# Last gate piece split on VectorE, four slots for w3, expert output biases gathered instead of multiplied

## The diff under test

Three things. GpSimd no longer makes the remainders of the last gate piece; VectorE makes them between its normalising passes, and the orders of VectorE, ScalarE and TensorE at the start are rearranged. w3 has four slots, filled as tiles ahead need them. The gates' transposes, the bias stack and its matmul go; GpSimd gathers each token's two bias rows, and VectorE adds them and the shared bias. Three of the memsets at the start go with the stack.

```diff
+            def last_low(k):
+                dve.wait_ge(S["w_high_ready"], k + 1)
+                V.tensor_tensor(proj(w_low)[:, k, I + E - LAST_COLS:], wg_last[:, k, :],
+                                proj(w_high)[:, k, I + E - LAST_COLS:].bitcast(F32), ALU.subtract
+                                ).then_inc(S["last_split"], 1)
...
+            def normalise(t):
+                V.tensor_scalar(xn[:, t, :], x_tiles(t, t + 1)[:, 0, :], mv[:, t, 0:1], ln[:, 1, t:t + 1], ALU.subtract,
+                                ALU.mult).then_inc(S["xn_ready"], 1)
+
+            for t in range(HALF):
+                row_stats(t)
+            row_scales(0)
             normalise(0)
-            for t in range(HALF):
+            last_low(0)
+            normalise(1)
+            last_low(1)
+            last_low(2)
+            transposed_low(0)
+            last_low(3)
+            normalise(2)
+            normalise(3)
+            transposed_low(1)
+            for t in range(2):
+                row_stats(HALF + t)
+            for t in range(2, HALF):
                 transposed_low(t)
-            normalise(1)
+            for t in range(2, HALF):
+                row_stats(HALF + t)
+            row_scales(1)
+            for t in range(HALF, NT):
+                normalise(t)
             for t in range(HALF, NT):
                 transposed_low(t)
...
# GpSimd
-            pool.memset(gates[:, :, E:E + 1], 1.0).then_inc(S["const_ready"], 1)
-            pool.memset(gateT[:].bitcast(F32), 0.0).then_inc(S["const_ready"], 1)
-            pool.memset(b3_stack[:].bitcast(F32), 0.0).then_inc(S["const_ready"], 1)
...
-            for k in range(HC):
-                pool.wait_ge(S["w_high_ready"], k + 1)
-                pool.tensor_tensor(proj(w_low)[:, k, I + E - LAST_COLS:], wg_last[:, k, :],
-                                   proj(w_high)[:, k, I + E - LAST_COLS:].bitcast(F32), ALU.subtract
-                                   ).then_inc(S["w_split"], 1)
+            pool.wait_ge(S["xn_ready"], NT)
             for c in range(LAST):
                 low_piece(wg_raw, c, HC + c + 1)
...
+            def gather_bias(t):
+                for k in range(TOP_K):
+                    pool.indirect_dma_start(
+                        out=bk[k][:, t % 2, :], out_offset=None, in_=expert_b3,
+                        in_offset=bass.IndirectOffsetOnAxis(ap=expert_k[k][:, t:t + 1], axis=0)
+                    ).then_inc(bk_loaded[t % 2], 16)
+
+            pool.wait_ge(S["w12_free"], 1)
+            for t in range(2):
+                gather_bias(t)
             pool.wait_ge(S["all_y_stored"], 1)
...
+                if t >= 2:
+                    gather_bias(t)
...
# ScalarE
             for t in range(HALF):
                 transposed_high(t)
-            ln_root(1)
-            silu_gate()
             act.wait_ge(gate_w_loaded[0], 16)
             high_piece(wg_raw, 0)
-            while unit[0] < HALF - 1:
+            ln_root(1)
+            for n in range(2):
                 silu_gate()
             for t in range(HALF, NT):
                 transposed_high(t)
-            silu_gate()
+            for n in range(2):
+                silu_gate()
...
# TensorE
-            for t in range(HALF):
+            for t in range(2):
                 transpose_rows(t)
             for n, (t, c) in enumerate(GATE_UNITS):
+                if n == 1:
+                    for later in range(2, HALF):
+                        transpose_rows(later)
                 if n == HALF:
                     for later in range(HALF, NT):
                         transpose_rows(later)
...
-                if n == NT + HALF + 1:
-                    pe.wait_ge(S["gates_ready"], 1)
-                    for q in range(NT):
-                        ins = TE.transpose(bank[6 + q // 4][0:E + 1, (q % 4) * P:(q % 4 + 1) * P], gates[:, q, :], ident[:])
-                    ins.then_inc(S["gateT_psum"], 1)
...
-                TE.matmul(dst[:], gateT[:, rows], b3_stack[:], start=True, stop=False)
...
# w3
-        w3 = sb("w3", [P, 2, H])
+        w3 = sb("w3", [P, 4, H])
...
                     sp.wait_ge(S["y_psum"], j - 1)
-                    next_w3(experts[j], j % 2, experts[j - 2])
+                    if j + 2 < FULL:
+                        next_w3(experts[j + 2], (j + 2) % 4, experts[j - 2])
...
# VectorE, per output tile
             def mix_experts(t):
 
                 b = t % 2
-                dve.wait_ge(yk_loaded[b], 16 * TOP_K * (t // 2 + 1))
-                dve.wait_ge(S["z_psum"], t + 1)
+                dve.wait_ge(bk_loaded[b], 16 * TOP_K * (t // 2 + 1))
                 if t >= 1:
                     dve.wait_ge(S["g_ready"], t)
-                step(V.scalar_tensor_tensor(mix, yk[0][:, b, :], val[0][:, t:t + 1], bank[Z_BANKS[b]][:], ALU.mult, ALU.add))
-                V.scalar_tensor_tensor(mix, yk[1][:, b, :], val[1][:, t:t + 1], mix, ALU.mult,
-                                       ALU.add).then_inc(S["mix_ready"], 1)
+                else:
+                    dve.wait_ge(S["b3_loaded"], 16)
+                step(V.scalar_tensor_tensor(mix, bk[0][:, b, :], val[0][:, t:t + 1], sb3_all[:], ALU.mult, ALU.add))
+                step(V.scalar_tensor_tensor(mix, bk[1][:, b, :], val[1][:, t:t + 1], mix, ALU.mult, ALU.add))
+                dve.wait_ge(yk_loaded[b], 16 * TOP_K * (t // 2 + 1))
+                step(V.scalar_tensor_tensor(mix, yk[0][:, b, :], val[0][:, t:t + 1], mix, ALU.mult, ALU.add))
+                step(V.scalar_tensor_tensor(mix, yk[1][:, b, :], val[1][:, t:t + 1], mix, ALU.mult, ALU.add))
+                dve.wait_ge(S["z_psum"], t + 1)
+                V.tensor_tensor(mix, mix, bank[Z_BANKS[b]][:], ALU.add).then_inc(S["mix_ready"], 1)
```

More of the change, by code:

```diff
@@ L56, in gated_block_kernel @@
     HALF = NT // 2
-    GATE_SPLITS = HC + NP_ - 1
+    GATE_HIGHS, GATE_SPLITS = HC + NP_ - 1, NP_ - 1
     BITS = 31
     ROUNDS = 5
-    STACKED = [slice(32 * n, 32 * n + E + 1) for n in range(3)]
-    STACK = 64 + E + 1
     X_PARTS = ((0, 2), (2, HALF), (HALF, NT))
@@ L108, in gated_block_kernel @@
         sb12 = sb("sb12", [P, 2 * SC])
-        b3_stack = sb("b3_stack", [STACK, H], F32R)
+        sb3_all = sb("sb3_all", [P, H])
         rb_all = sb("rb_all", [P, 2, E])
@@ L136, in gated_block_kernel @@
         shT, shT_low = overlay([("shT", [P, SC, T], F32)], [("shT_low", [P, SC, T], F32R)])
-        gateT = sb("gateT", [STACK, T], F32R)
         ident = sb("ident", [P, P])
@@ L168, in gated_block_kernel @@
         val = [sb(f"val{k}", [P, NT]) for k in range(TOP_K)]
-        gates = sb("gates", [P, NT, E + 1])
+        expert_k = [sb(f"expert_k{k}", [P, NT], I32) for k in range(TOP_K)]
         rank_e = sb("rank_e", [P, E])
@@ L226, in gated_block_kernel @@
         ssil = y_sb
-        b3_all = y_sb[0:E + 1, 1, :]
         xg_slots = [xg[:, 0, :], xg[:, 1, :], xg_more[:, 0, :], xg_more[:, 1, :]]
@@ L231, in gated_block_kernel @@
         yk = [xg, xgT]
+        bk = [w12[:, :, k * H:(k + 1) * H] for k in range(TOP_K)]
         o_sb = y_sb
@@ L235, in gated_block_kernel @@
             up_w_loaded0 up_w_loaded1 up_w_loaded2 shared_loaded down_w_loaded0 down_w_loaded1 down_w_loaded2 down_w_loaded3
-            ln_var ln_root xn_ready xn_stored xnT_psum xnT_high_ready xnT_split w_high_ready w_split
+            ln_var ln_root xn_ready xn_stored xnT_psum xnT_high_ready xnT_split w_high_ready w_split last_split
             sw12_high_ready sw12_split wd_high_ready wd_split
             logits_ready exp_in exp_out picks_ready
-            rank_ready gates_ready gateT_psum gateT_high_ready gateT_ready b3_high_ready b3_split z_high_ready z_split lists_ready b12_loaded one_tile_ready tile_b12_psum tile_b12_ready list_zeroed list_scattered list_loaded
+            rank_ready z_high_ready z_split lists_ready b12_loaded one_tile_ready tile_b12_psum tile_b12_ready list_zeroed list_scattered list_loaded
             gate_psum s_ready mag_ready thr_ready0 thr_ready1 act_counted0 act_counted1 bad_ready0 bad_ready1
@@ L242, in gated_block_kernel @@
             shared_psum ssil_ready shT_ready
-            w12_loaded0 w12_loaded1 w12_loaded2 w12_loaded3 w3_loaded0 w3_loaded1 xg_loaded0 xg_loaded1 xg_loaded2 xg_loaded3 xgT_psum xgT_ready
-            h_psum sil_ready hT_ready y_psum y_ready y_stored0 y_stored1 all_y_stored y_zero y_zeroed
-            up_psum su_ready sdT_psum sdT_high_ready sdT_split down_psum z_psum yk_loaded0 yk_loaded1
+            w12_loaded0 w12_loaded1 w12_loaded2 w12_loaded3 w3_loaded0 w3_loaded1 w3_loaded2 w3_loaded3 xg_loaded0 xg_loaded1 xg_loaded2 xg_loaded3 xgT_psum xgT_ready
+            h_psum sil_ready hT_ready y_psum y_ready y_stored0 y_stored1 all_y_stored y_zero y_zeroed w12_free
+            up_psum su_ready sdT_psum sdT_high_ready sdT_split down_psum z_psum yk_loaded0 yk_loaded1 bk_loaded0 bk_loaded1
             x_again0 x_again1 mix_ready g_ready o_ready out_stored0 out_stored1 dve_step""".split()
```

(99 more changed lines are left out.)

## What the kernel has to compute

```python
def _L0_attn_ref(x, w_gate, w_up, w_down):
    s = silu(einsum('bsh,ih->bsi', x, w_gate))
    _, idx = top_k(-abs(s), int(0.5 * I))          # the smaller half of each row
    s = s with s[rows, idx] = 0
    s = s * einsum('bsh,ih->bsi', x, w_up)
    return einsum('bsi,hi->bsh', s, w_down)

def _L0_ffn_ref(x, ...):
    scores = softmax(xt @ router_w + router_b) + router_bias
    # 2 of 4 groups are kept, then 2 of 16 experts; gate[t, e] = scores there, 0 elsewhere
    for each expert e:
        h = silu(xt @ w1 + b1) * (xt @ w2 + b2)
        y = y + gate[:, e, None] * (h @ w3 + b3)
    z = silu(xt @ sw1 + sb1) * (xt @ sw2 + sb2) @ sw3 + sb3
    return y + z

xn = layernorm(x)                                  # 1024 tokens x 512
out = x + _L0_attn_ref(xn, ...) * silu(_L0_ffn_ref(xn, ...))   # I = 1376, all float32
```

## Baseline

| | before |
|---|---|
| median of 3 runs | 301.63 us (301.45 to 301.85) |
| profiled execution | 302.72 us |
| its span | 300.9 us |
| TensorE busy | 290.7 us (97%) |
| TensorE weight loads | 245.7 us (82%) |
| VectorE busy | 203.5 us (68%) |
| ScalarE busy | 139.6 us (46%) |
| GpSimd busy | 67.7 us (22%) |
| granted TensorE clock | 1.0 (share of full speed) |

### Its profile

One profiled execution on the slowest core, in us unless ns is written; L12 is line 12 of the kernel. 1 busy time (PEld: TensorE's weight loads), 2 busy tenths in 40 slices (PEclk: granted clock), 3 DMA queues, 4 the chain that ended last, 5 costly groups with the idle time before them and its releaser, 6 DMA issues.

```text
span 300.9 us, 4311 instructions
## 1 busy us (share of the span) xinstructions
PE 290.7 (97%) x1545; PEld 245.7 (82%) x1545; DVE 203.5 (68%) x445; ACT 139.6 (46%) x226; POOL 67.7 (22%) x72
## 2 busy tenths in 40 slices
PE   4899999999999999999999999899999999999995
PEld 4798888888788888888889888788788888888885
DVE  4974188899989998977776997733657523541532
ACT  1557464498496210676677455556813220211200
POOL 5509200077700202000020333200054122102000
PEclk9999999999999999999999999999999999999999
DMA  6929980000460114321012989932256424232101
GB/s 236 363 82 314 390 332 0 0 1 3 121 257 0 26 51 164 119 85 54 0 36 71 386 281 307 330 117 78 106 175 176 143 70 139 75 109 97 70 37 36
DMA packets 19851, 40.90 MB, mean 136 GB/s; under 512 B 2513, under 2 KB 4353, under 8 KB 19826
## 3 DMA queue, kind: packets, MB, share of 16 engines
q1 hardware_dynamic: 16690, 32.15, 30.6%
q0 software_dynamic: 3136, 8.43, 9.3%
HBM read 27.97 MB, written 12.61 MB: 135 GB/s over the span
## 4 chain that ended last, share of the span: by engine, by line
PE 76%; DVE 11%; ACT 9%; DMA 1%; issue 1%; DVEq 0%; SPq 0%; ACTq 0%
PE bank L1164 19%; PE bank L1166 19%; PE bank L1165 19%; PE bank L1276 8%; ACT act_junk L547 7%; PE bank L1285 5%; PE bank L1324 3%; PE bank L1248 2%; DVE s L990 2%; DMA s<-x 1%; DVE mag_rows L760 1%; DVE stats L743 1%; DVE xnT_low L734 1%; PE bank L1336 1%; ACT w_high L539 1%
## 5 line engine op out<-in xcount | busy, mean ns | idle before, releaser
L1164 PE MATMUL bank<-w_high,xnT_high 128*128 128x512 f32 (+2 forms) x192 | 71.8, 374 | 0.7 <-DVE xnT_low L734 0.7
L1166 PE MATMUL bank<-w_high,xnT_low 128*128 128x512 f32 (+2 forms) x192 | 71.5, 373 | 0.0
L1165 PE MATMUL bank<-w_low,xnT_high 128*128 128x512 f32 (+2 forms) x192 | 71.5, 372 | 0.0
L547 ACT ACTIVATE act_junk<-mag_rows,cur 128x1376 bf16<-128x1376 f32 x25 | 36.1, 1443 | 13.8 <-DVE cur L919 7.7
L1164 PEld LDWEIGHTS bank<-w_high,xnT_high 128*128 128x128 f32 x192 | 36.1, 188 | 6.7 <-DVE xnT_low L734 1.1
L1165 PEld LDWEIGHTS bank<-w_low,xnT_high 128*128 128x128 f32 x192 | 36.1, 188 | 5.6
L1166 PEld LDWEIGHTS bank<-w_high,xnT_low 128*128 128x128 f32 x192 | 36.1, 188 | 5.4
L1164 PE MATMUL bank<-w_high,sdT_high 128*128 128x512 f32 (+3 forms) x99 | 36.9, 373 | 0.0
L1166 PE MATMUL bank<-w_high,sdT_low 128*128 128x512 f32 (+3 forms) x99 | 36.7, 370 | 0.0
L1165 PE MATMUL bank<-w_low,sdT_high 128*128 128x512 f32 (+3 forms) x99 | 36.5, 369 | 0.0
L1126 DVE TENSOR_TENSOR y_sb<-mix_g,bank 128x512 f32<-128x512 f32 x7 | 4.8, 688 | 34.6 <-PE bank L1166 33.9
(11 more groups left out here) (210 smaller groups left out, 516.9 us busy)
## 6 DMA issues: line engine op xcount, KB each, us to landing
slot_y<-y_sb SPq DMA_DIRECT2D x1, 4096.0 KB, 17.5
slot_y<-y_sb SPq DMA_DIRECT2D x16, 256.0 KB, 3.8
s<-w_gate_t SPq DMA_DIRECT2D x2, 1024.0 KB, 12.4
xn_rows<-mag_rows SPq DMA_DIRECT2D x1, 2048.0 KB, 9.0
w_raw<-w_up_t SPq DMA_DIRECT2D x2, 1024.0 KB, 6.7
w<-expert_w SPq DMA_DIRECT2D x4, 512.0 KB, 4.0
w_more<-expert_w SPq DMA_DIRECT2D x4, 512.0 KB, 5.2
w_raw<-w_down_t SPq DMA_DIRECT2D x2, 1024.0 KB, 7.1
```

Of the source, the lines that this page charges most:

```text
L547: nc.scalar.activation(act_junk[:], mag[:, i, :], ACT.Sign, bias=cur[h][:, 0, i:i + 1], scale=-1.0, accum_out=signs[h][:, i:i + 1]).then_i ...
L1164: TE.matmul(dst, stat_high, mov_high, start=first, stop=False)
L1165: TE.matmul(dst, stat_high, mov_low, start=False, stop=False)
L1166: return TE.matmul(dst, stat_low, mov_high, start=False, stop=last)
```

## Forecast, written ahead of the run

TensorE, busy for 97% of the span, was taken to bound the kernel. Terms 1.3 + 0.9 + 1.9 + 0.9 = 5.0 us, less a little for new waits, gave 296.9 us, range 295.6 to 299.0.

## Measured

Faster: a run takes 1.0% less time than it did.

The changed kernel takes 298.9 us (median of 4, 297.94 to 299.3) against 301.74 us before (median of 4, 301.45 to 302.44): a ratio of 0.9898, 95% interval 0.9869 to 0.9927, or 2.8 us less. The forecast was 296.9 us, in a range of 295.6 to 299.0. The median lies 0.1 us inside the range's upper end. The two profiled executions lie 3.7 us apart, 302.72 and 298.98 us: the trace before was of an execution about 1 us above its kernel's median.

A forecast was written before the change was run, and what follows sets the result against it.

The forecast's parts named there:

- the start: Gate projection: with GpSimd silent beside VectorE's passes, the fifth unit starts near 22.8 us instead of 24.13, gaining 1.3 us.
- removed TensorE work: Dense TensorE stretches: eight gate transposes go, 0.87 us, and eight output tiles' bias matmuls, 0.24 us each or 1.9 us.
- a removed wait: Where the second expert begins: TensorE's 0.9 us wait, put down to hT, read as late w3 load; four slots end it.
- new waits: Where TensorE runs ahead of VectorE's search: waits that appear there take a little off the summed gain.
- the gathers and the five-pass mix off the path: Output tiles: VectorE's mix adds about 2 us in a period over 10 us, gathers start well ahead; no time lost.
- The other side: TensorE's clock falls between warm-up and first projection, five-pass mix delays each tile 0.5 us: about 303 us; slower 0.05.

## Review

### Why the forecast had the sign but not the size

The forecast added 1.3 us from the start, 0.9 and 1.9 from removed TensorE work and 0.9 from a removed wait, and allowed a little for new waits: about 4.7 us in all. The medians moved by 2.8. That the result still lies in the stated range is in part luck, since two of its terms came out small and the range's upper end, 299.0 us, was worked out from neither. All terms did come in one pair of traces, 297.9 us for the changed kernel against 302.72 before: 1.1 us at the start, 0.9 for the wait and 3.0 for the work. That pair sets a fast execution against a slow one.

**Main cause: TensorE does less in dense stretches.** Eight gate transposes (0.87 us) and eight bias matmuls (0.24 us each) went, 2.8 us by the trace. With the change of the biases alone (bias rows gathered and added by VectorE, the transposes and matmuls gone), and the order of the old start and the old w3 slots, one set of runs went from 301.71 to 299.08 us, 2.6 us less, where the whole change went from 301.74 to 298.9. On another chip the same part alone gave 1.8 us (302.44 to 300.61); the execution traced there lost 1.4 us at the start and gained 3.0 behind it. The traces say the same with the waits taken out: from the first projection after the second half's transposes to VectorE's last operation, less TensorE's waits, the trace before has 273.7 us, and the seven traces without these matmuls have 270.7 to 271.0. The tile period at the end fell from 10.54 to 10.30 us, just that matmul. This term of the sum was right, and so was the step that put the gathers and the five-pass mix off the path: VectorE still waits 1.55 us for TensorE in such a tile.

**The start was mis-sized.** The forecast took 1.3 us from the fifth unit of the gate projection (the first after the second half's transposes), which stood at 24.13 us in the trace before. The changed kernel reaches it at 23.14 us and, in a second trace, at 22.99. But with only the biases changed, and the start's work division and order as before, it came at 23.35 and 23.38 us in two traces (the second with a longer warm-up) and at 25.56 in a third. The old start moves with the moment at which GpSimd's subtractions meet VectorE's passes: four passes took 3.88 us in the trace before, 3.22 in one of the others. In the slow one the subtractions began at 8.24 us instead of 9.27 and met VectorE's small operations as well. The step that failed is reading one execution's start, of a run 1.0 us above its median, as the usual one. Those three traces lack three memsets of the old start and warm TensorE up 1.4 us earlier; whether that moves the fifth unit too isn't shown, as the kernel before was traced once. Against the good case the new start is worth some 0.3 us, against the worst 2.5. What it is worth in the median isn't settled: on one chip adding it to the kernel with only the biases changed took that from 300.61 to 299.0 us, while on another that kernel already stood at 299.08, and the intervals overlap. The lower figure on the first chip goes with the clock: of the seven executions behind 300.61 us, four had a mean granted clock of 0.992 to 0.994, and the other three took 299.08 to 299.75 us.

**w3 was mis-sized too.** The 0.9 us wait was rightly read as a late w3 load, not as one for `hT`, the hidden product that the profile names: TensorE resumed 0.1 us after that load had landed, and with four slots the wait is gone. But with two slots it was 0.2 us in the trace of an otherwise changed kernel, and 0.3, 0.7 and 0.8 in the three traces with only the biases changed, and the medians with two and four slots are equal, 299.0 and 299.08 us.

**A wait came that the sum allowed only "a little" for.** In the profiled execution the first store of an expert tile's output took 8.78 us to land instead of about 6 (in the trace before it was issued at 169.16 us, and the copy behind it ran at 175.24), ScalarE stood in the copy that needs the buffer, VectorE's second threshold search ended late and TensorE waited 0.9 us for its last result. In a second trace of the changed kernel ScalarE stood for 2.29 us instead of 3.59, and TensorE did not wait. With three of the four down-weight loads issued behind the second store, the first store landed after 3.7 us, the wait was gone, and the kernel took 297.91 us (four executions within 0.34 us) against 299.08. So the loads ahead of the store make it late, and this costs 0.9 us in an execution where the search is late by it. That it costs the whole 1.2 us in the median isn't shown: two of the four executions behind 299.08 us had a mean granted clock of 0.994 and took 299.3 and 300.28 us, no trace shows why, and the fastest took 297.9. The Trainium skill, page "DMA: Bandwidth & Descriptors", section "Issuing engines are not separate DMA queues", says that transfers started by different engines run on the same 16 DMA engines and interleave. In the changed kernel's trace, from 155 to 182 us, packets of SyncE's queue took 44.7% and those of GpSimd's 25.9% of the 16 engines' time, which agrees. Only SyncE's loads were moved; what GpSimd's gathers add to the store's time no run here shows.

**The other side did not come.** The forecast's way to a slower kernel was a fall of TensorE's clock between warm-up and first projection. In the changed kernel's two traces the granted clock is 1.00 there. Three of its eight timed executions had a mean of 0.994 (299.3, 299.3 and 300.28 us); they were not traced, so a fall at the start isn't ruled out for them. The clock did fall in one traced execution with only the biases changed, to 0.63 and 0.69 in two stretches of 2.5 us, after TensorE had idled 3.55 us; there GpSimd still worked beside VectorE. The other part of that way, 0.5 us a tile from the five-pass mix, did not come: the tile period fell to 10.30 us.

### What to carry to other kernels

Price work that leaves the bounding engine in a dense stretch from its rows; here the trace's 2.8 us came back as 3.0 us behind the start in one trace and as 2.6 us in one pair of medians. Price a removed wait only after asking whether the profiled execution is a typical one: here it was 1 us above its median, and the late weight load that cost 0.9 us in it cost 0.2 to 0.8 in four other traces. When a bounding engine runs ahead, look for the in-order engine that stands behind a buffer's store, and try issuing bulk loads that nobody needs yet behind that store: here it then landed after 3.7 us, where it had taken 8.78. When executions of one kernel spread, compare their granted clocks before their medians.

### What was not expected of the hardware

While GpSimd subtracted SBUF tiles, VectorE's operations on four elements a partition took 0.83 and 0.88 us, where they take 0.16 or 0.17 without it; four normalising passes, of which two or three ran beside it, took between 3.16 and 3.88 us, and four without it 1.92. The Trainium skill, page "GPSIMD Engine Reference", section "Specifications", says that GpSimd's SBUF interfaces are shared with VectorE, with contention for VectorE's instructions in a 2-port mode or with two SBUF inputs. The operation of 0.88 us has two such inputs, so that trace agrees; the passes and the one of 0.83 us read one full tensor each, and no run here shows in which mode they ran. With GpSimd silent, the same passes took 0.50 to 0.55 us each in the changed kernel.
